# Linear attention with an MX block: the product of Q and the state in 32x32 tiles, one copy per attention bank, and a TensorE loop of ten turns

**Profile.** The page is one execution under the profiler, slowest core; times in us unless marked ns, Lnnn a source line. Parts: engine busy times, 40 slices in busy tenths (PEclk is TensorE's granted clock), DMA queues, the critical chain, the costliest instruction groups (busy, mean ns, idle before and its releaser), DMA issues.

```text
span 2535.9 us, 62336 instructions
## 1 busy us (share of the span) xinstructions
PE 2475.8 (98%) x24082; PEld 2058.8 (81%) x24082; DVE 2088.7 (82%) x4177; ACT 1139.3 (45%) x2058; POOL 994.5 (39%) x1482
## 2 busy tenths in 40 slices
PE   6999999999999999999999999999999999999996
PEld 4888888888888888888888888888888888888885
DVE  6888888888888888888888888888888888888875
ACT  4444445444444444454444454444444444544442
POOL 1233344343344343443433443434443334434334
PEclk8999999999999999999999999999999999999998
DMA  4011011110111110111110111101111101111001
GB/s 157 14 51 49 17 41 50 41 50 25 41 41 41 50 50 17 41 50 41 50 34 33 41 43 48 50 17 41 50 41 50 46 20 41 50 41 50 25 26 34
DMA packets 57483, 107.55 MB, mean 42 GB/s; under 512 B 6768, under 2 KB 7152, under 8 KB 56816
## 3 DMA queue, kind: packets, MB, share of 16 engines
q1 hardware_dynamic: 57456, 107.18, 12.8%
HBM read 73.60 MB, written 33.55 MB: 42 GB/s over the span
## 4 chain that ended last, share of the span: by engine, by line
PE 86%; DVE 8%; ACT 3%; issue 2%; DMA 1%; POOL 0%; DVEq 0%; POOLq 0%; SPq 0%
PE work L345 14%; PE work L347 13%; PE work L346 13%; PE score L345 9%; PE score L347 9%; PE score L346 9%; PE work L362 6%; PE score L436 4%; PE work L462 4%; DVE A L878 3%; PE work L455 2%; PE work L411 1%; PE state_bank L477 1%; ACT xn L599 1%; DVE oT_lo L885 1%
## 5 line engine op out<-in xcount | busy, mean ns | idle before, releaser
L878 DVE TENSOR_TENSOR A<-score,causal 128x512 f32<-128x512 f32 x512 | 316.8, 680 | 0.6 <-PE score L436 0.6
L1063 POOL TENSOR_TENSOR x_res<-x_res,o_buf 128x512 f32<-128x512 f32 x128 | 166.3, 1299 | 294.2 <-ACT o_buf L599 294.2
L1053 POOL TENSOR_TENSOR rs_f<-ve_f,minus_half 128x1 f32<-128x1 f32 x128 | 70.3, 549 | 419.8 <-DVE ve_f L797 419.8
L345 PE MATMUL work<-wv_hi,xT_hi 128*128 128x512 f32 x512 | 215.3, 420 | 0.0
L345 PE MATMUL score<-xT_hi,wq_hi 128*128 128x512 f32 x512 | 207.1, 404 | 7.3 <-DVE KT L816 7.3
L345 PE MATMUL score<-xT_hi,wk_hi 128*128 128x512 f32 x512 | 206.4, 403 | 6.2 <-issue 6.2
L345 PE MATMUL work<-wo_hi,oT_hi 128*128 128x512 f32 x512 | 202.7, 396 | 2.2 <-DVE oT_lo L885 1.9
L1072 POOL TENSOR_TENSOR xd<-q,xs 128x512 f32<-128x512 fp8e4 x128 | 148.3, 1159 | 137.6 <-PE work L362 137.6
L347 PE MATMUL work<-wv_hi,xT_lo 128*128 128x512 f32 x512 | 201.0, 393 | 0.0
L346 PE MATMUL score<-xT_lo,wq_hi 128*128 128x512 f32 x512 | 200.7, 392 | 0.0
L346 PE MATMUL work<-wv_lo,xT_hi 128*128 128x512 f32 x512 | 200.5, 392 | 0.0
(11 more groups left out here) (130 smaller groups left out, 6523.4 us busy)
## 6 DMA issues: line engine op xcount, KB each, us to landing
x_in<-in_x SPq DMA_DIRECT2D x128, 256.0 KB, 3.5
x_res<-in_x SPq DMA_DIRECT2D x128, 256.0 KB, 2.6
out<-f_buf SPq DMA_DIRECT2D x96, 256.0 KB, 2.0
out<-xd SPq DMA_DIRECT2D x32, 256.0 KB, 2.0
V<-in_wk SPq DMA_DIRECT2D x1, 1024.0 KB, 6.0
QT<-in_wq SPq DMA_DIRECT2D x1, 1024.0 KB, 7.5
kc<-in_wo SPq DMA_DIRECT2D x1, 1024.0 KB, 9.4
A<-in_wf SPq DMA_DIRECT2D x1, 1024.0 KB, 11.4
```

The costliest lines, as they stand in the source:

```text
L345: nc.tensor.matmul(dst, st_hi(c), mv_hi(c), start=(c == 0), stop=False)
L878: nc.vector.tensor_tensor(A[:, j, :, :], score_bank[j][:], causal[:].unsqueeze(1).to_broadcast([P, G, P]), ALU.mult).then_inc(a_set, 1)
L1053: nc.gpsimd.tensor_tensor(rs[n][:, b:b + 1], ve[n][:, b:b + 1], minus_half[:], ALU.pow).then_inc(rs_set[n], 1)
L1063: nc.gpsimd.tensor_tensor(x_res[:, b, :], x_res[:, b, :], o_buf[:, b % 2, :], ALU.add).then_inc(r_set, 1)
```

**Old kernel.**

- time, median of 3: 2538.85 us
- profiled execution, own time: 2537.71 us
- its span: 2535.9 us
- TensorE busy: 2475.8 us (98%)
- VectorE busy: 2088.7 us (82%)
- ScalarE busy: 1139.3 us (45%)
- GpSimd busy: 994.5 us (39%)
- granted TensorE clock, mean: 0.993

**Reference program.**

```python
x = x + layernorm(attention(layernorm(x)))
x = x + layernorm(ffn(layernorm(x)))

# attention
q, k, v = (x @ W.T + b split into 16 heads of 32, for W, b of q, k, v)
q, k = elu(q) + 1, elu(k) + 1
kv_cum = cumsum(einsum('bhtd,bhte->bhtde', k, v), axis=2)
numerator = einsum('bhtd,bhtde->bhte', q, kv_cum)
denominator = maximum(einsum('bhtd,bhtd->bht', q, cumsum(k, axis=2)), 1e-6)
return (numerator / denominator, heads joined) @ Wo.T + bo

# ffn: x and weight rounded in blocks of 32 to an FP6 (E2M3) grid with a scale of amax / 7.5
return dequantised_x @ dequantised_weight.T + bias
```

**Modification.**

- Q times the state becomes `past_products`: for all four sequences at once, one matmul of 32 rows and 32 columns for each sequence and head, into the four score banks. S has 32 columns per group instead of 128.
- ScalarE copies the four score banks to `past_att` in SBUF (`past`), and then copies one sequence of it into each attention bank (`seed`) before `attend` adds A times V. S is written by one copy at the end of a turn. The rows of Wo are reordered on the way in, because heads are now laid out by group within a bank.
- On TensorE v(0) goes ahead of the denominators, f(3) ahead of `spread`, and v(1), v(2), v(3) stand around `past_products` and `scores(0)`, no longer among the later scores. BANK_ORDER follows.
- The carry copy of the scan goes from VectorE to ScalarE.
- The layer-norm statistics (`stats`) are split into `seen`, `join` and `widen`, and the quantisation into `greatest`, `scale`, `quantise`, so that other instructions stand between them on VectorE. The order on VectorE, ScalarE and GpSimd is new.
- TensorE's loop runs ten turns a round instead of one. The other engines keep one turn a round.

The core of the diff:

```diff
...
 W0, W1, W2 = range(3)
 BANK_ORDER = [
     (("o", 3), W0), (("xd", 0), W1), (("f", 0), W2), (("xd", 1), W1), (("f", 1), W0), (("xd", 2), W1),
-    (("f", 2), W2), (("xd", 3), W1), (("den", 0), W0), (("v", 0), W2), (("kn", 0), W1), (("f", 3), W0),
-    (("v", 1), W1), (("x", 0), W2), (("att", 0), W0), (("kn", 1), W2),
-    (("v", 2), W1), (("o", 0), W2), (("x", 1), W0), (("att", 1), W1), (("kn", 2), W0),
-    (("v", 3), W2), (("o", 1), W0), (("x", 2), W1), (("att", 2), W2), (("kn", 3), W1),
-    (("x", 3), W0), (("o", 2), W1), (("att", 3), W0),
+    (("f", 2), W2), (("xd", 3), W1), (("v", 0), W0), (("den", 0), W2), (("kn", 0), W1), (("f", 3), W0),
+    (("v", 1), W1), (("v", 2), W2), (("v", 3), W0), (("x", 0), W1), (("att", 0), W2),
+    (("kn", 1), W0), (("o", 0), W1), (("x", 1), W0), (("att", 1), W2),
+    (("kn", 2), W1), (("o", 1), W0), (("x", 2), W1), (("att", 2), W2),
+    (("kn", 3), W0), (("x", 3), W1), (("o", 2), W0), (("att", 3), W2),
...
-        S = sb("S", [P, NSEQ, G, P])
+        S = sb("S", [P, NSEQ, G, DH])
+
+        past_att = sb("past_att", [P, NSEQ, HPG, P])
...
                     if cur:
                         if b == 0:
-                            pe.wait_ge(qn_set, count(i, 3))
+                            pe.wait_ge(past_set, count(i, HPG - 1))
                         cols = slice(b * P, (b + 1) * P)
                         for g in range(G):
                             for j in range(HPG):
...
-                def attend(b):
-                    if cur:
-                        take(i, ("att", b), here, before)
+                def past_products():
+
+                    if cur:
                         if first:
                             pe.wait_ge(state_zeroed, 1)
                         else:
-                            pe.wait_ge(s_set, count(i - 1, b))
-                        att = by_group(bank(("att", b))[:])
-                        for g in range(G):
-                            nc.tensor.matmul(att[:, g, :], S[:, b, g, :], QT[:, g, b * P:(b + 1) * P],
-                                             start=(g == 0), stop=False, skip_group_check=True)
+                            pe.wait_ge(s_set, count(i - 1, 0, 1))
+                        wait_apart(pe, qn_set, count(i, 3))
+                        for b in range(NSEQ):
+                            for g in range(G):
+                                for j in range(HPG):
+                                    rows = slice(j * DH, (j + 1) * DH)
+                                    last = nc.tensor.matmul(score_bank[j][g * DH:(g + 1) * DH, b, :], S[rows, b, g, :],
+                                                            QT[rows, g, b * P:(b + 1) * P], start=True, stop=True)
+                        last.then_inc(past_mm, 1)
+
+                def attend(b):
+                    if cur:
                         pe.wait_ge(a_set, count(i, b * HPG + HPG - 1, 16))
                         pe.wait_ge(v_set, count(i, b))
-                        for g in range(G):
-                            for j in range(HPG):
+                        pe.wait_ge(seeded, count(i, b))
+                        att = by_group(bank(("att", b))[:])
+                        for j in range(HPG):
+                            for g in range(G):
                                 feats = slice((g * HPG + j) * DH, (g * HPG + j + 1) * DH)
-                                last = nc.tensor.matmul(att[j * DH:(j + 1) * DH, g, :], V[:, b, feats],
+                                last = nc.tensor.matmul(att[g * DH:(g + 1) * DH, j, :], V[:, b, feats],
                                                         A[:, j, g, :], start=False, stop=True,
                                                         skip_group_check=True)
                         last.then_inc(att_mm, 1)
...
                 xd_transposes(3)
+                v(0)
                 denominators()
-                v(0)
                 kn(0)
+                f(3)
                 spread()
-                f(3)
+                v(1)
+                past_products()
+                v(2)
                 scores(0)
-                v(1)
+                v(3)
                 x_transposes(0)
                 attend(0)
                 state(0)
                 kn(1)
                 scores(1)
-                v(2)
                 if cur:
                     o(i, 0)
                 x_transposes(1)
@@ -546,7 +561,6 @@
                 state(1)
                 kn(2)
                 scores(2)
-                v(3)
...
-            with pe.Fori(1, TILES - 1) as i:
-                turn(i, {-1, 0, 1}, {-1, 0, 1})
+
+            with pe.Fori(1, TILES - 1, 10) as i:
+                for more in range(10):
+                    turn(i + more, {-1, 0, 1}, {-1, 0, 1})
...
+                def carry(g):
+
+                    if cur:
+                        act.wait_ge(scanned, count(i, g))
+                        nc.scalar.copy(KT[:, g, :, CARRY], kc[:, g, :, SEG - 1]).then_inc(kc_set, 1)
+
                 def kn(b):
                     if cur:
                         act.wait_ge(kn_tr, count(i, b))
+                        if b > 0:
+                            act.wait_ge(st_mm, count(i, b - 1))
+                        elif not first:
+                            act.wait_ge(st_mm, count(i - 1, NSEQ - 1))
                         nc.scalar.copy(Kn[:], bank(("kn", b))[:]).then_inc(kn_set, 1)
...
-                def state(b):
-                    if cur:
-                        act.wait_ge(st_mm, count(i, b))
-                        for j in range(HPG):
-                            rows = slice(j * DH, (j + 1) * DH)
-                            last = nc.scalar.copy(S[rows, b, :, rows], state_bank[rows, b, :, :])
-                        last.then_inc(s_set, 1)
+                def past(j):
+                    if cur:
+                        act.wait_ge(past_mm, count(i, 0, 1))
+                        nc.scalar.copy(past_att[:, :, j, :], score_bank[j][:]).then_inc(past_set, 1)
+
+                def seed(b):
+
+                    if cur:
+                        take(act, i, ("att", b), {0}, set())
+                        if b == 0:
+                            act.wait_ge(past_set, count(i, HPG - 1))
+                        nc.scalar.copy(bank(("att", b))[:],
+                                       past_att[:, b, :, :].rearrange("p j t -> p (j t)")).then_inc(seeded, 1)
+
+                def state():
+                    if cur:
+                        act.wait_ge(st_mm, count(i, NSEQ - 1))
+                        nc.scalar.copy(S[:], state_bank[:]).then_inc(s_set, 1)
...
+                state()
...
-            def stats(tile, n, b, src):
-                nc.vector.bn_stats(bn[n][:, b, :], src).then_inc(seen[n], 1)
+            def join(tile, n, b):
+
+                if n == "x" and not (isinstance(tile, int) and tile == 0):
+                    dve.wait_ge(rstd_set[n], count(tile - 1, b))
                 wait_apart(dve, seen[n], count(tile, b))
                 nc.vector.bn_aggr(mv[n][:, b, :], bn[n][:, b, :]).then_inc(joined[n], 1)
+
+            def widen(tile, n, b):
                 dve.wait_ge(joined[n], count(tile, b))
                 nc.vector.tensor_scalar(ve[n][:, b:b + 1], mv[n][:, b, 1:2], LN_EPS, None,
                                         ALU.add).then_inc(var_set[n], 1)
...
                         dve.wait_ge(k_set, count(i, g))
-                        if first and g == 0:
+                        if not first:
+                            dve.wait_ge(kc_set, count(i - 1, g))
+                        elif g == 0:
                             dve.wait_ge(carry_zeroed, 1)
                             dve.wait_ge(seq_set, 2)
                         nc.vector.tensor_tensor_scan(kc[:, g, :, :].rearrange("p b t -> p (b t)"),
                                                      in_seq[:].rearrange("p b t -> p (b t)"),
                                                      KT[:, g, :, :].rearrange("p b t -> p (b t)"),
                                                      0.0, ALU.mult, ALU.add).then_inc(scanned, 1)
-                        dve.wait_ge(scanned, count(i, g))
-                        nc.vector.tensor_copy(KT[:, g, :, CARRY], kc[:, g, :, SEG - 1]).then_inc(kc_set, 1)
...
-                for b in range(NSEQ):
-                    divide(b)
-                v_bias(0)
+                divide(0)
+                divide(1)
+                divide(2)
+                divide(3)
+                if nxt:
+                    join(i + 1, "x", 1)
                 f_bias(3)
-                f_stats(1)
+                v_bias(1)
+                f_seen(3)
+                if nxt:
+                    x_seen(i + 1, 2)
+                    widen(i + 1, "x", 1)
+                    join(i + 1, "x", 2)
+                    x_seen(i + 1, 3)
+                if prev:
+                    widen(i - 1, "f", 2)
+                v_bias(2)
                 mask(0)
```

(231 more changed lines are left out.)

65 lines of the change are left out of this document (40 added, 25 removed).

**Estimate beforehand.** The prediction took TensorE to bound the kernel: 2539 us less 72 for the product and 6 for the loop gave 2461, and 13 allowed for VectorE's stalls made 2474 us, between 2450 and 2512.

**Effect.** Faster: a run takes 2.2% less time than it did.

The kernel after takes 2482.39 us (median of 4 runs, 2481.46 to 2484.94), the kernel before 2538.45 us beside it (4 runs). The ratio is 0.978, 95% interval 0.9763 to 0.9797: 56 us faster.

The account below looks back on a forecast made before the run.

Parts of the forecast that it names:

- TensorE bounds the kernel: Whole kernel: TensorE is busy 98% of the span, so work taken from it shortens the turn unless another engine falls behind.
- The 79 us of the prediction: TensorE's turn in the kernel before: the prediction took it to last about 79 us.
- The product would shrink from 3.96 to 1.7 us: Q times the state on TensorE, each turn: 128 records of 32x32 at 1.7 us, saving about 2.25 us, 72 in all.
- the prediction's strongest way to a slower kernel: Q times the state: tiles overlap only in rows, 4.5 us; with VectorE's stalls about 2563 us; slower overall had chance 0.09.
- Ten turns a round would save 6 us: TensorE's loop end costs 0.21 us; ten turns a round drop 27 of 30, saving about 6 us.
- VectorE would have almost no slack and stall TensorE by 0.4 us a turn: First scores to turn's end: shrinks to about 27 us against VectorE's 28; late masks or low parts cost 13 us in all.
- ScalarE's copies out of the score banks would hardly show: Four copies on ScalarE need about 2.4 us behind a v projection of 2.8 us, so they hardly show.
- the likeliest case: Whole kernel after the change: predicted time 2474 us; chance of being faster 0.88.

**Why the prediction was right, and which of its steps were wrong.**

The main cause of the 56 us is TensorE's time for Q times the state. It fell from 4.18 us a turn, as 128x128 products against a block-diagonal state, to 1.83 us as 32x32 tiles; over 32 turns that is 75 us. With the same matmuls taken over all 128 rows instead, this block took 7.99 us and the kernel 2680.7 us. The two jumps back of the loop of ten turns, 14 us, and about 0.5 us a turn in the projections take part of the 75 us back. The gain also needs the split layer-norm statistics: with each of them in one piece again the kernel took 2504.2 us. No run undid by themselves the carry's move to ScalarE, the copies that take the place of the old start of the attention banks, or the new order, so their shares are not known.

- TensorE bounds the kernel, so its work is what counts: right. It is busy in 98% of the span in both kernels, and a steady turn, one that holds no jump back of the loop of ten, fell from 77.21 to 75.11 us. (The 79 us of the prediction were the span divided by 32, with start and end in it.)
- The product would shrink from 3.96 to 1.7 us, 72 us in all: right in mechanism and nearly in size, 4.18 to 1.83. Of the four products before, the last of the turn had cost 1.21 us instead of 0.99, because the attention behind it waited for a mask. The 1.7 us were priced by the state product, 13 ns a record, though its matmuls have 32 columns to go through and these have 128; that the rate carried over, with 14 ns, was not certain from any row. 32x32 tiles overlap both in rows and in columns: 128 records at 14 ns each, where 32 records of A times V, tiles in columns alone, take 28 ns each. The Trainium skill, page "TensorE: Matmul & The Clock Gate", section "Part 3: Packing small matmuls — row/col tiling", says that tiles of 32 rows and 32 columns run at the same time, up to 16 of them. The trace agrees that they overlap both ways: with overlap in rows only, the prediction's strongest way to a slower kernel, the block would have taken 4.5 us and not 1.83.
- Ten turns a round would save 6 us: this step failed. The 0.21 us at a turn's end was right as the price of a jump back in the kernel before, and wrong as the price of one in another loop. In the kernel before all of a turn's TensorE code stays on hand: 0.29 MB of instructions are read in the whole run. Ten turns do not stay (3.62 MB are read), and each of the two jumps back makes TensorE stand still for 5 us and then run at half clock, 7.44 and 7.00 us longer turns. The loop of ten alone, in the kernel before, cost 6 us instead of saving 6. In the changed kernel a round of one turn is far worse, 2658.4 us, because the change adds 96 matmul records a turn and even one turn no longer stays; with 96 records taken out of the turn again the jump cost 0.2 us as before. So with this turn the change pays only without a jump back at every turn, and the best form was no loop at all on TensorE, 2466.6 us. The way to a slower kernel that the runs showed was this one, and the prediction did not name it.
- VectorE would have almost no slack and stall TensorE by 0.4 us a turn, 13 us: this step failed too. Between 800 and 1596 us TensorE waits for no other engine. The prediction read the stretch from the first scores to the turn's end as 36.5 us with VectorE busy 30.9, in a window that ran 1.75 us into the next turn; the stretch itself is 34.47 us with 29.09. It expected 27 us with 28 us of VectorE's work, and 24.89 us with 21.12 were measured. What it had too high is the work that stays: of nine `bn_stats` in the stretch before, three are left, and three bias additions have gone as well, to a place ahead of the first masks or into the next turn. That it summed the lengths of instructions, 0.68 us for a mask, counts less: consecutive ones overlap, and the four masks of one sequence take 2.48 us, not 2.72. The warning was near the mark all the same: with the statistics in one piece again, a wait of 0.26 us appears in each turn, the turn grows by 0.52 us and the kernel takes 2504.2 us.
- ScalarE's copies out of the score banks would hardly show: right, as TensorE waits for no other engine.
- Missing from the sum: about 0.5 us a turn, 17 us, that the new order costs TensorE in its projections, where more of them now stand between narrow blocks (56.47 us a turn for the twenty instead of 55.86).

The time came out 8 us above the likeliest case. The loop was off by about 14 us one way (6 us of gain forecast; 0.24 us saved at each of 28 turns' ends and 14.4 us lost at two), the VectorE term was 13 us too high the other way, and the unnamed 17 us stand against a product that gave 3 us more than counted and some 6 us gained at the turn's end and in the first and last turns. That the size came out so close is in part luck: these errors cancel.

**What to carry to other kernels.**

Where TensorE is busy throughout, look for products that multiply zeros, such as a block-diagonal operand; as 32x32 tiles, with each one in other rows than the one before it, they took less than half the time here. Count what that adds in instructions: a loop body that stays on hand jumps back for 0.2 us, one just 13% larger for 7 us, and for a loop the page of the profile shows which case it is by the megabytes that the instruction queue reads. And where a change leaves less time for another engine between two steps of TensorE, keep its small dependent instructions apart with other work between them; here that was worth 22 us.

**What the runs showed of the hardware that was not expected.**

- The price of a backward jump on TensorE rises sharply between two sizes of loop: 0.21 to 0.25 us idle in loops of 752 matmul records, 3.5 to 4.5 us idle in one of 848, and 4.5 to 5.9 us in loops of ten turns. Straight code of 30 turns reads as much as the loops of ten (3.52 MB) and has no such stop between its turns.
- After such a stop the granted clock is 0.50 for 4.5 us (the twelve matmuls of the first projection behind it take 5.03 us instead of 2.87); after the stops of 0.21 us it stays at 1.00.
- Matmuls of 128 rows by 32 columns that go to the same columns four in a row take 62 ns a record, against 28 and 32 ns in two blocks where the columns change every time. The order of one block was not varied by itself, so that it is the order is argued.
